# Half-row scatters in two chains, token weights behind the rows, packed low-rank B, four buffers

### What is the reference?

```python
x = x + tanh(g_xattn[0]) * xattn(ctx, ctx, layernorm(x), ssm_kernel, D, 8)
n = layernorm(x)                                   # 4096 tokens x 1024
scores = softmax(einsum('bsh,he->bse', n, G))      # 8 experts
value, indices = top_k(scores, 2)
w = einsum('bsk,bske->bse', value, one_hot(indices, 8))
gated = silu(n @ gate_w[e].T) * (n @ up_w[e].T)    # 128 wide, for each chosen expert e
out = sum over e of w[e] * (gated @ down_w[e].T + (n @ lora_A[e].T) @ lora_B[e].T)   # rank 16
x = x + tanh(g_ffn[0]) * out
```

### What does the change do?

The output is seen as half rows, twice as many. Each slot's result goes out in two indirect transfers of half rows, each waiting only for the same half of the slot before. The token weights are stored behind the rows of `normed`, which get 8 elements longer, so that a row's gather brings them; VectorE picks the slot's own expert out of the eight. Low-rank B is copied in the routing block into packed arrays in DRAM, four transfers for the first two experts, which are waited for, and twelve for the rest; later loads take whole rows. `slot_rows`, `wrow` and `made` get four buffers, and the loops over the slots are unrolled by four.

```diff
--- before.py
+++ after.py
@@ -61,6 +61,9 @@
 LANDED = 32 * NT // E + 48
 SLOTS = 2 * TOKENS // P + E - 1
 SG = SLOTS + 1
+RW = L + E
+NB = 4
+BACK = SLOTS // NB
 
 
 def view(ap, dims, shift=0):
...
@@ -767,14 +771,22 @@
         self.lb = ctx.enter_context(nc.sbuf_tensor("lora_b", [P, 2, L], F32R))
         self.landed = ctx.enter_context(nc.semaphore("weights_landed"))
         self.lb_zero = ctx.enter_context(nc.semaphore("lb_zero"))
+        self.packed = ctx.enter_context(nc.semaphore("packed"))
+
+    def pack(self, eng, w_d, b_d, e):
+
+        part = bass.AP(tensor=w_d.tensor, offset=w_d.offset + NT // E * e * P * WT + WQ,
+                       ap=[[WT, P], [P * WT, NT // E], [1, BQ]])
+        to = bass.AP(tensor=b_d.tensor, offset=b_d.offset + e * R * L, ap=[[NT // E * BQ, P], [BQ, NT // E], [1, BQ]])
+        eng.dma_start(to, part).then_inc(self.packed, 16)
+
+    def load_b(self, eng, bhi_d, blo_d, e):
+
+        for n, d in enumerate((bhi_d, bhi_d, blo_d)):
+            eng.dma_start(self.lb[n * ST:n * ST + R, e % 2, :].bitcast(F32), d[e]).then_inc(self.landed, 16)
 
     def load(self, eng, whi_d, wlo_d, e, singly=False):
 
-        for n, d in enumerate((whi_d, whi_d, wlo_d)):
-            to = self.lb[n * ST:n * ST + R, e % 2, :].bitcast(F32).rearrange("r (m q n) -> r m q n", m=P // R, n=BQ)
-            part = bass.AP(tensor=d.tensor, offset=d.offset + NT // E * e * P * WT + WQ,
-                           ap=[[P // R * WT, R], [WT, P // R], [P * WT, NT // E], [1, BQ]])
-            eng.dma_start(to, part).then_inc(self.landed, 16)
         if singly:
             eng.wait_ge(self.landed, LANDED * e + 48)
         for q in range(NT // E):
...
@@ -789,16 +801,16 @@
 
 
     def __init__(self, nc, ctx):
-        self.buffer = [ctx.enter_context(nc.sbuf_tensor(f"slot_rows{p}", [P, L], F32)) for p in range(2)]
-        self.landed = [ctx.enter_context(nc.semaphore(f"rows_landed{p}")) for p in range(2)]
+        self.buffer = [ctx.enter_context(nc.sbuf_tensor(f"slot_rows{p}", [P, RW], F32)) for p in range(NB)]
+        self.landed = [ctx.enter_context(nc.semaphore(f"rows_landed{p}")) for p in range(NB)]
 
     def gather(self, eng, keep, normed_d, k):
-        eng.indirect_dma_start(out=self.buffer[k % 2][:], out_offset=None, in_=normed_d,
+        eng.indirect_dma_start(out=self.buffer[k % NB][:], out_offset=None, in_=normed_d,
                                in_offset=bass.IndirectOffsetOnAxis(ap=keep.token[:, k:k + 1], axis=0)) \
-            .then_inc(self.landed[k % 2], 16)
-
-
-def route_tokens(nc, keep, weights, rows, logits, constants, normed_d, whi_d, wlo_d, weight_d, spare_d):
+            .then_inc(self.landed[k % NB], 16)
+
+
+def route_tokens(nc, keep, weights, rows, logits, constants, normed_d, whi_d, wlo_d, bhi_d, blo_d, weight_d, spare_d):
 
...
+                link(V.scalar_tensor_tensor(out=row_at[:], in0=IDX[:, 0:SG], scalar=-1.0, in1=spare[:], op0=ALU.add, op1=ALU.add))
+                for c in range(2):
+                    V.tensor_scalar(keep.dest[c][:], row_at[:], 2.0, float(c), ALU.mult, ALU.add)
 
             @block.sync
             def _(eng):
                 eng.wait_ge(weights.lb_zero, 1)
+                eng.dma_start(spare_d, normed_d[0:P, 0:L]).then_inc(spare_out, 16)
                 for e in range(2):
                     weights.load(eng, whi_d, wlo_d, e)
-                eng.dma_start(spare_d, normed_d[0:P, :]).then_inc(spare_out, 16)
                 eng.wait_ge(rt, at["weights"])
                 eng.dma_start(weight_d, wt[:]).then_inc(weight_out, 16)
+                for e in range(2):
+                    weights.pack(eng, whi_d, bhi_d, e)
+                    weights.pack(eng, wlo_d, blo_d, e)
+                eng.wait_ge(weights.packed, 64)
+                for e in range(2):
+                    weights.load_b(eng, bhi_d, blo_d, e)
+                for e in range(2, E):
+                    weights.pack(eng, whi_d, bhi_d, e)
+                    weights.pack(eng, wlo_d, blo_d, e)
                 eng.wait_ge(weights.landed, 2 * LANDED)
                 eng.wait_ge(spare_out, 16)
                 eng.wait_ge(weight_out, 16)
@@ -966,8 +990,9 @@
                                                 number[:, part].rearrange("p (t o) -> p t o", o=1).to_broadcast([P, NT // 2, SG]),
                                                 ALU.mult).then_inc(num_done, 1)
 
+                eng.wait_ge(weight_out, 16)
                 eng.wait_ge(token_done, 1)
-                for k in range(2):
+                for k in range(NB):
                     rows.gather(eng, keep, normed_d, k)
 
             @block.tensor
...
@@ -1027,8 +1053,8 @@
         ht_ready, hhi_done, hlo_done = sem("ht_ready"), sem("hhi_done"), sem("hlo_done")
         d_ready = sem("d_ready")
         d_out = [sem(f"d_out{c}") for c in range(2)]
-        w_in = [sem(f"wrow_in{p}") for p in range(2)]
-        scattered = sem("scattered")
+        wrow_done = sem("wrow_done")
+        scattered = [sem(f"scattered{c}") for c in range(2)]
 
         def table(kind, k):
@@ -1037,47 +1063,36 @@
 
             @block.sync
             def _(eng):
+                eng.wait_ge(weights.packed, 32 * E)
                 for x in range(2, E):
 
                     eng.wait_ge(d_ready, eng.value_load(keep.ends[0:1, x - 2:x - 1], min_val=1, max_val=SLOTS))
+                    weights.load_b(eng, bhi_d, blo_d, x)
                     weights.load(eng, whi_d, wlo_d, x, singly=True)
 
             @block.gpsimd
             def _(eng):
-                def row_weights(k):
-                    p = k % 2
-                    if k > 1:
-                        eng.wait_ge(d_out[0], k - 1)
-                        eng.wait_ge(d_out[1], k - 1)
-                    eng.indirect_dma_start(out=wrow[p][:], out_offset=None, in_=weight_d,
-                                           in_offset=bass.IndirectOffsetOnAxis(ap=keep.weight_at[:, k:k + 1], axis=0)) \
-                        .then_inc(w_in[p], 16)
-
                 def scatter(k):
 
-                    eng.wait_ge(d_out[0], k + 1)
-                    eng.wait_ge(d_out[1], k + 1)
-                    if k:
-                        eng.wait_ge(scattered, 16 * k)
-                    eng.indirect_dma_start(out=rows_d,
-                                           out_offset=bass.IndirectOffsetOnAxis(ap=keep.dest[:, k:k + 1], axis=0),
-                                           in_=made[k % 2][:], in_offset=None, compute_op=ALU.add).then_inc(scattered, 16)
-
-                row_weights(0)
-                row_weights(1)
+                    for c in range(2):
+                        eng.wait_ge(d_out[c], k + 1)
+                        if k:
+                            eng.wait_ge(scattered[c], 16 * k)
+                        eng.indirect_dma_start(out=rows_d,
+                                               out_offset=bass.IndirectOffsetOnAxis(ap=keep.dest[c][:, k:k + 1], axis=0),
+                                               in_=made[k % NB][:, c * HALF:(c + 1) * HALF], in_offset=None,
+                                               compute_op=ALU.add).then_inc(scattered[c], 16)
+
                 for k in range(SLOTS):
-                    if k == 0:
-                        eng.wait_ge(xt_ready, 1)
-                        rows.gather(eng, keep, normed_d, 2)
-                    if k + 3 < SLOTS:
-                        eng.wait_ge(xt_ready, k + 2)
-                        rows.gather(eng, keep, normed_d, k + 3)
+                    if k + NB < SLOTS:
+                        eng.wait_ge(xt_ready, k + 1)
+                        eng.wait_ge(wrow_done, k + 1)
+                        rows.gather(eng, keep, normed_d, k + NB)
                     if k:
                         scatter(k - 1)
-                        if k + 1 < SLOTS:
-                            row_weights(k + 1)
                 scatter(SLOTS - 1)
-                eng.wait_ge(scattered, 16 * SLOTS)
+                for c in range(2):
+                    eng.wait_ge(scattered[c], 16 * SLOTS)
 
             @block.scalar
             def _(eng):
...
@@ -1097,48 +1113,63 @@
                                    view(GU[p][:], [[0, 3], [1, R]], 2 * F)).then_inc(lr_done, 1)
                     nc.scalar.activation(h[p][:, 0:F], GU[p][:, 0:F], ACT.Silu).then_inc(silu_done, 1)
                     if not first:
-                        copy_out(k - 1, 1 - p)
+                        copy_out(k - 1, (q - 1) % NB)
                     eng.wait_ge(ht_ready, k + 1)
                     nc.scalar.copy(ht_hi[p][:], HT[:, 0:2 * P]).then_inc(hhi_done, 1)
 
-                def copy_out(k, p):
+                def copy_out(k, q):
                     eng.wait_ge(d_ready, k + 1)
-                    eng.wait_ge(w_in[p], 8 * (k - p) + 16)
-                    if not (isinstance(k, int) and k < 2):
-                        eng.wait_ge(scattered, 16 * (k - 1))
```

(105 more changed lines are left out.)

### What did one profiled run look like?

The page is one execution under the profiler, slowest core; times in us unless marked ns, Lnnn a source line. Parts: engine busy times, 40 slices in busy tenths (PEclk is TensorE's granted clock), DMA queues, the critical chain, the costliest instruction groups (busy, mean ns, idle before and its releaser), DMA issues. The chain is left out here.

```text
span 1617.5 us, 32903 instructions
## 1 busy us (share of the span) xinstructions
PE 1438.4 (89%) x10482; PEld 1389.6 (86%) x10483; DVE 1141.3 (71%) x1770; ACT 774.1 (48%) x1359; POOL 1135.7 (70%) x765
## 2 busy tenths in 40 slices
PE   4999999999999999999999997369888897788883
PEld 4999999999999999999999996368778787788772
DVE  3999999999999999999999995834333343343331
ACT  5656566566566566566566561023233232233331
POOL 7988988988988988988988980325444454444442
PEclk9999999999999999999999997579999999999997
DMA  5776776776776676776676661636878977879674
GB/s 193 224 219 206 223 218 202 225 219 206 220 218 204 223 221 206 218 222 204 219 224 204 217 211 61 188 91 142 222 182 186 228 156 194 205 165 228 142 154 66
DMA packets 119819, 313.61 MB, mean 194 GB/s; under 512 B 31136, under 2 KB 31648, under 8 KB 119776
## 3 DMA queue, kind: packets, MB, share of 16 engines
q1 hardware_dynamic: 97072, 238.78, 47.5%
q0 software_dynamic: 22720, 74.50, 21.8%
HBM read 214.07 MB, written 99.68 MB: 194 GB/s over the span
## 5 line engine op out<-in xcount | busy, mean ns | idle before, releaser
L529 DVE TENSOR_REDUCE oT<-z 128x128 f32<-128x1280 f32 x256 | 380.5, 1486 | 7.8
L630 PE MATMUL Y<-kvhi,t_hi 128*128 128x288 f32 x1280 | 382.6, 299 | 0.0
L631 PE MATMUL Y<-kvlo,t_hi 128*128 128x288 f32 x1280 | 377.7, 295 | 0.0
L632 PE MATMUL Y<-kvhi,t_lo 128*128 128x288 f32 x1280 | 377.0, 295 | 0.0
L304 POOL TENSOR_TENSOR kvlo<-kv,kvhi 128x1152 fp32r<-128x1152 f32 x128 | 340.8, 2688 | 0.0
L1062 POOL DMA_INDIRECT out<-made,dest x71 | 113.9, 1604 | 241.6 <-DMA out<-made,dest 223.3
L287 POOL TENSOR_TENSOR kv<-cT 128x768 f32<-128x768 f32 x128 | 238.6, 1864 | 7.8 <-DMA cT<-in_c 7.8
L631 PEld LDWEIGHTS Y<-kvlo,t_hi 128*128 128x128 f32 x1280 | 240.9, 188 | 0.0
L632 PEld LDWEIGHTS Y<-kvhi,t_lo 128*128 128x128 f32 x1280 | 240.8, 188 | 0.0
L630 PEld LDWEIGHTS Y<-kvhi,t_hi 128*128 128x128 f32 x1280 | 240.6, 188 | 0.0
L512 DVE TENSOR_TENSOR z<-Y,qT 128x512 f32<-128x512 f32 x256 | 176.8, 691 | 50.4 <-PE Y L632 41.5
(11 more groups left out here) (161 smaller groups left out, 3463.6 us busy)
## 6 DMA issues: line engine op xcount, KB each, us to landing
cT<-in_c SPq DMA_DIRECT2D x32, 768.0 KB, 8.1
t_hi<-khi SPq DMA_DIRECT2D x64, 384.0 KB, 3.7
t_lo<-klo SPq DMA_DIRECT2D x64, 384.0 KB, 5.0
u_hi<-kshi SPq DMA_DIRECT2D x64, 320.0 KB, 5.9
u_lo<-kslo SPq DMA_DIRECT2D x64, 320.0 KB, 6.9
x_nat<-in_x SPq DMA_DIRECT2D x32, 512.0 KB, 4.1
out<-x_new SPq DMA_DIRECT2D x32, 512.0 KB, 4.8
normed<-n SPq DMA_DIRECT2D x32, 512.0 KB, 7.5
```

Source lines behind the costliest of these rows:

```text
L529: nc.vector.tensor_reduce(oT[p][:, 2 * r:2 * r + 2, h * IB:(h + 1) * IB], view(z[s][:], [[ZC, 2], [2, IB], [2 * IB, ZS], [1, 2]]), AX.XY, ...
L630: nc.tensor.matmul(out, w_hi[:, w], m_hi[:, c, :], start=start, stop=False)
L631: nc.tensor.matmul(out, w_hi[:, w], m_lo[:, c, :], start=False, stop=False)
L632: return nc.tensor.matmul(out, w_lo[:, w], m_hi[:, c, :], start=False, stop=stop)
```

### How long did it take before?

| what | before |
|---|---|
| time, median of 3 runs | 1625.37 us (1623.47 to 1626.22) |
| the profiled execution | 1619.27 us, span 1617.5 us |
| TensorE busy over the span | 1438.4 us (89%) |
| GpSimd busy over the span | 1135.7 us (70%) |
| share of the scatters (`out<-made,dest`) in the chain that ended last | 28% |
| scatter: issue on GpSimd (L1062), mean of 71 | 1604 ns |
| GpSimd's idle time ahead of the scatters, and of it, waiting for a scatter to land | 241.6 us, 223.3 us |
| scatter: from issue to landing, median | 6.4 us |
| token weights to DRAM: from issue to landing | 12.0 us |

### What happened to the run time?

Faster: a run takes 3.1% less time than it did.

The kernel took 1573.27 us (median, 1570.30 to 1574.02) beside 1624.42 us for the kernel before on the same chip: ratio 0.9691, 95% interval 0.9675 to 0.9707. The profiled executions have spans of 1568.5 and 1617.5 us, 49.0 us apart.

The account below looks back on a forecast made before the run. The prediction took the expert loop to be bound by one chain of scatters, each waiting for the landing before it. Its sum was 1625 - 57 (loop) + 13 (routing block) = 1581 us, range 1552 to 1612.

Parts of the forecast that it names:

- the wait for a scatter's landing set the pace before: Expert loop: each slot's scatter waits for the previous landing; 7.5 us a slot, 532.7 us for 71 slots, gain 57 us.
- TensorE would then set the pace: Expert loop after the change: 6.1 us of matmuls a slot, pace near 6.3 us in quiet stretches.
- The price of such a chain: Half-row scatters: landing about 5.2 us from issue instead of 6.4, with 0.7 us of waking up some 6 us.
- a half row's issue stays near 1.6 us: GpSimd's queue in the loop: 1.6 + 1.6 + 0.94 us and gaps of 0.3 us, about 5 us a slot.
- 0.98 us of issue that goes away: GpSimd's token-weight gather in each slot: removed with its landing, which ScalarE and VectorE sometimes wait for.
- TensorE with its waits makes 6.7 us on average: Expert loop: average pace 6.7 us a slot, so 476 us in place of 533, a gain of 57 us.
- sixteen packing transfers in the routing block cost 13 us: Ahead of the loop: SyncE's packing transfers, at 0.7 to 2.33 us each, end the routing block an estimated 13 us later.
- the DMA engines might be the true limit: Strongest way to slower: halves take as long as wholes, pace stays 7.5 us, about 1638 us; slower in all had 0.07.

### Why was the prediction right, and which terms were off?

The main cause of the gain is the cut of the scatter's chain in two. Put back to one chain of whole rows, with all else of the change kept, the kernel took 1615.30 us; with the two chains it takes 1573.27 us; and with the two chains alone the kernel before came down to 1588.47 us from 1622.85 us.

- That the wait for a scatter's landing set the pace before: right. The loop went from 7.43 to 6.67 us a slot, 53.6 us, where the prediction had 57 us (from 7.5 to 6.7 us with the tail).

- That TensorE would then set the pace, at 6.1 us of matmuls a slot: this holds only for the first quiet stretch, where TensorE is busy 36.00 us of 36 and takes 5.98 us a slot. After it the half rows' own chains mostly do, as the whole rows' did before: from 1120 us on their landings are 51.4% of the chain that ended last. The price of such a chain was right: the prediction had a landing at about 5.2 us and some 6 us from one half to the next; measured are 5.08 and 5.51 us, and 5.84 and 6.27 us. What it missed is that this is about as long as TensorE's work on a slot, so that the chains stay the bound for most of the loop.

- That a half row's issue stays near 1.6 us and GpSimd then needs about 5 us a slot: right, 1566 ns and 5.03 us (1.57 + 1.55 + 1.01 us and three gaps of 0.30 us). What this is worth wasn't priced. The token-weight gather was counted as 0.98 us of issue that goes away; in fact it decides how much of their room the two chains can use. With a fourth issue GpSimd needs 6.4 us a slot, more than the 6.19 us that the loop takes when no weights are loaded, and more than the 5.78 us with which the changed kernel catches up after its slot of 8.95 us: a small gather put back in its place, whose words nothing uses, took the kernel to 1591.82 us, 18.4 us above the 1573.43 us of the same kernel without it (B packed in the one and in pieces in the other, which made no difference that was seen). So the weights behind the rows are the second part of the change, and they need more than two row buffers (with two, 1765.13 us). Packing B is neither: with B in pieces as before the time was 1573.43 us, and 1573.27 us with B packed.

- That TensorE with its waits makes 6.7 us on average: the number is right, but it was worked out from nothing and its reason was left open, so luck has a part in it. The reason is mostly the weight loads. Six times in the loop they pass through the DMA engines beside the half rows, and slots then take up to 9.00 us instead of 6.2. With the loads of experts 2 to 7 left out, the pace was 6.19 us and the time 1538.55 us, 35 us less. So of the 0.69 us between 6.67 and TensorE's 5.98 the loads are 0.48, and the chains of half rows the rest. The Trainium skill, "DMA: Bandwidth & Descriptors", section "Issuing engines are not separate DMA queues", says that transfers started by SyncE and by GpSimd run on the same 16 engines and interleave. This case agrees, with 6.67 us a slot beside SyncE's loads and 6.19 without.

- That sixteen packing transfers in the routing block cost 13 us: this term was too large. The loop began 4.3 us later, not 13, and not for the packing. The prediction took 0.7 to 2.33 us of issue for each packing transfer, from the loads of B in pieces before; but for the first (11.03 us, right behind the weight loads) each took about 0.64 us, and the last was out at 1052.3 us, before VectorE was done. What the loop waits for is GpSimd, which issues four gathers before it leaves the routing block in place of two. From VectorE's row numbers to the loop's first transposes it is 12.36 us; with two buffers, and so two gathers, 9.43 us, with the packing in place; with four and no packing 12.64 us. So this term was some 9 us too large, and the gain in the loop some 3 us smaller than forecast, 53.6 and not 57 us. That leaves 5 of the 8 us between the 1581 us of the forecast and the 1573 us measured; the rest lies in the difference between the medians (51.2 us apart) and the profiled executions (49.0 us) and in the rounding of the start.

- That the DMA engines might be the true limit, at a busy share of 0.77 to 0.86 before, so that halves take as long as wholes: they don't. In a quiet stretch the whole row's transfer took 6.25 us from issue to landing before; a half row took 5.08 and 5.51 us after, with two of them in flight. The chain's period follows that, 7.07 us a slot before and 5.84 and 6.27 us after: each half waits only for the same half of the slot before, and a half lands sooner than a whole. The Trainium skill, on the same page in the section "Rules for kernel authors", advises against two transfers to disjoint partition halves, since they share the same engines and serialize. Here the halves are columns, and the gain lies in waiting for one half while the other is under way.

### What carries over to other kernels?

Where each transfer must wait for the landing of the last one, cut the data into independent chains: here the waits overlapped, though the bytes and the cost of issuing one transfer stayed. The chain is shortened and not gone: half a row still took 5.1 to 5.5 us to land, where a whole one took 6.25. Before doing so, add up what the issuing queue will need in one round; a second issue pays fully only if something else leaves that queue, as the weight gather did here (6.4 us a slot with it, 5.03 us without, against the 6.19 us that the rest of the loop needs). And when a buffer gets another reader, count again how early it can be refilled.

### What did the runs show that was not expected?

The DMA busy share didn't tell how much more the engines could move. After the change it read 0.93 at 177 GB/s in the first quiet stretch (1100 to 1136 us), and 0.95 at 253 GB/s in the next one, with weight loads (1136 to 1162 us). Before, a quiet stretch read 0.73 at 150 GB/s (1100 to 1127 us). So the half rows go with a higher share, also for the bytes moved; why wasn't tested. And the cost of issuing a scatter doesn't follow its bytes: 1566 ns for 128 rows of 2 KB, 1604 ns for 128 rows of 4 KB. How it goes with the number of rows wasn't varied.
